# Gate/up pairs on a Trainium2 chip: the first product copied into the bank of the next ones

### What is the reference?

```python
# one core: x is [2048, 1024]; n = layernorm
def attn(x):
    bound = circ_conv(x, bind_key)
    hologram = decay_matrix @ bound      # d ** (t - s) for t >= s, d = sigmoid(decay)
    return x + gate * circ_corr(hologram, unbind_key)

x = x + n(attn(n(x)))
g = n(x) @ w_gate.T / 127      # hidden size 3072
u = n(x) @ w_up.T / 127
x = x + n((silu(g) * u) @ w_down.T / 127)
```

### Which lines change?

Before, ScalarE copied product 1 of each weight to an SBUF buffer U1, and VectorE added U1 to product 6 (U2), to products 6 and 7 (U3) and to products 6, 7 and 4. Now ScalarE copies product 1 from bank a into bank b, and products 6, 7 and 4 are accumulated on top of it there; ScalarE copies what stands in bank b to U2 after product 6 and to U3 after product 7. VectorE keeps two sums per weight ("c22" and "c12"), four in a pair, as tensor_tensor. The scale UPS moves from the sums to the four products for H, all now scalar_tensor_tensor. The order of the blocks, the rotation of the seven banks, and the signals that free them change accordingly. Down products wait for H of slices 22 and 23 only in front of those slices, and retrieval 5 waits for its columns one by one.

```diff
     def retrieve(t, fc, wait=None):
-                if fc == 0 and t == 5 and a == 0:
-                    e.wait_ge(*zt_v[1, 5])
+                if fc == 0 and t == 5 and a in (0, 3, 5):
+                    e.wait_ge(*zt_v[1, a])
...
     # TensorE, pair
             block(hf, k, 0, 1, a0, True, False)
...
-            e.wait_ge(*free[b0])
-            block(hf, k, 0, 6, b0, True, False)
             e.wait_ge(*free[c0])
             block(hf, k, 0, 5, c0, True, False)
             e.wait_ge(*free[a1])
             block(hf, k, 1, 1, a1, True, False)
+            e.wait_ge(*pair_copy[hf, k, "p1", 0])
+            block(hf, k, 0, 6, b0, False, False)
             e.wait_ge(*weight_sum[hf, k, 1, 4])
-            e.wait_ge(*free[b1])
-            block(hf, k, 1, 6, b1, True, False)
-            e.wait_ge(*u1_done[hf, k, 0])
-            block(hf, k, 0, 2, a0, False, True)
-            e.wait_ge(*part_done[hf, k, "u2", 0])
-            block(hf, k, 0, 7, b0, False, False)
             e.wait_ge(*free[c1])
             block(hf, k, 1, 5, c1, True, False)
-            e.wait_ge(*u1_done[hf, k, 1])
+            e.wait_ge(*pair_copy[hf, k, "p1", 1])
+            block(hf, k, 1, 6, b1, False, False)
+            block(hf, k, 0, 2, a0, False, True)
+            e.wait_ge(*pair_copy[hf, k, "u2", 0])
+            block(hf, k, 0, 7, b0, False, False)
             block(hf, k, 1, 2, a1, False, True)
-            e.wait_ge(*part_done[hf, k, "u2", 1])
+            e.wait_ge(*pair_copy[hf, k, "u2", 1])
             block(hf, k, 1, 7, b1, False, False)
+            e.wait_ge(*pair_copy[hf, k, "u3", 0])
+            block(hf, k, 0, 4, b0, False, True)
             e.wait_ge(*part_done[hf, k, "c22", 0])
             block(hf, k, 0, 3, c0, False, True)
-            block(hf, k, 0, 4, b0, False, True)
+            e.wait_ge(*pair_copy[hf, k, "u3", 1])
+            block(hf, k, 1, 4, b1, False, True)
             e.wait_ge(*part_done[hf, k, "c22", 1])
             block(hf, k, 1, 3, c1, False, True)
-            block(hf, k, 1, 4, b1, False, True)
...
     # TensorE, down
                 if fc == 0 and tl in (0, 4):
-                    e.wait_ge(*part_done[hf, 11, "h", 3 if tl == 0 else 1])
+                    e.wait_ge(*part_done[hf, 10, "h", 2])
...
                 for f in range(NH):
+                    if fc == 0 and tl in (0, 4) and f >= 22:
+                        e.wait_ge(*part_done[hf, 11, "h", (0 if f == 22 else 3) if tl == 0 else 2])
...
     # VectorE
         def part(hf, k, name, m, dst, bank, src):
-            e.scalar_tensor_tensor(dst[:], BK[bank], (1.0, UPS)[m], src[:], ALU.mult,
-                                   ALU.add).then_inc(*part_done.up(hf, k, name, m))
+            e.tensor_tensor(dst, BK[bank], src[:], ALU.add).then_inc(*part_done.up(hf, k, name, m))
         def h_part(hf, k, i, r, c, src):
             e.wait_ge(*silu_part[hf, k, i])
-            e.tensor_tensor((H, HB)[hf][2 * k + r][:, 512 * c:512 * c + 512], SILP[i][:], src[:],
-                            ALU.mult).then_inc(*part_done.up(hf, k, "h", i))
+            e.scalar_tensor_tensor((H, HB)[hf][2 * k + r][:, 512 * c:512 * c + 512], SILP[i][:], UPS, src,
+                                   ALU.mult, ALU.mult).then_inc(*part_done.up(hf, k, "h", i))
         def pair(hf, k):
...
+            h_part(hf, k, 0, 0, 0, BK[a1])
+            e.wait_ge(*pair_copy[hf, k, "u3", 0])
+            part(hf, k, "c22", 0, U3[0][:], c0, U3[0])
+            e.wait_ge(*pair_copy[hf, k, "u3", 1])
+            part(hf, k, "c22", 1, U3[1][:], c1, U3[1])
+            e.wait_ge(*part_done[hf, k, "c22", 1])
+            h_part(hf, k, 1, 1, 1, U3[1][:])
             e.wait_ge(*block_done[hf, k, 0, 3])
+            part(hf, k, "c12", 0, U2[0][:], c0, U2[0])
+            e.wait_ge(*block_done[hf, k, 1, 4])
+            h_part(hf, k, 3, 1, 0, BK[b1])
             e.wait_ge(*block_done[hf, k, 1, 3])
+            part(hf, k, "c12", 1, BK[c1], c1, U2[1])
+            e.wait_ge(*part_done[hf, k, "c12", 1])
+            h_part(hf, k, 2, 0, 1, BK[c1])
...
     # ScalarE, pair
+            def copy(name, m, dst, bank):
+                e.activation(dst, BK[bank], AF.Identity, bias=0.0, scale=1.0).then_inc(*pair_copy.up(hf, k, name, m))
...
+            for m, a, b in ((0, a0, b0), (1, a1, b1)):
+                e.wait_ge(*block_done[hf, k, m, 1])
+                e.wait_ge(*pair_free[hf, k, b])
+                copy("p1", m, BK[b], a)
+            for m, b in ((0, b0), (1, b1)):
+                e.wait_ge(*block_done[hf, k, m, 6])
...
+                copy("u2", m, U2[m][:], b)
             e.wait_ge(*block_done[hf, k, 0, 2])
             silu_of(0, BK[a0])
+            for m, b in ((0, b0), (1, b1)):
+                e.wait_ge(*block_done[hf, k, m, 7])
...
+                copy("u3", m, U3[m][:], b)
             e.wait_ge(*part_done[hf, k, "c22", 0])
             silu_of(1, U3[0][:])
+            e.wait_ge(*block_done[hf, k, 0, 4])
+            silu_of(3, BK[b0])
             e.wait_ge(*part_done[hf, k, "c12", 0])
             silu_of(2, U2[0][:])
-            e.wait_ge(*part_done[hf, k, "c21", 0])
-            silu_of(3, U1[0][:])
```

More of the change, by code:

```diff
@@ L173, in program @@
           dict(zip((5, 6, 7, 4), ((X2T, 1024, 512), (WGU[0], 512, 0), (WGU[1], 512, 0), (WGU[2], 512, 0)))))
-    U1 = [sbuf(f"u1{j}", 512, F32, 2048, o)[0] for j, o in enumerate((GOFF, VOFF[0]))]
-    U2 = [sbuf(f"u2{j}", 512, F32, 2048, o)[0] for j, o in enumerate((GOFF + 2048, VOFF[0] + 2048))]
+    U2 = [sbuf(f"u2{j}", 512, F32, 2048, o)[0] for j, o in enumerate((GOFF, VOFF[0]))]
     U3 = [sbuf(f"u3{j}", 512, F32, 2048, o)[0] for j, o in enumerate((X2SOFF, VOFF[1]))]
@@ L206, in program @@
         sig(n) for n in ("aconst", "xha", "zta", "sq", "sqx", "x2", "x2ta"))
-    silu_done, u1_done, silu_part, y_done = (sig(n) for n in ("silu", "u1", "silp", "y"))
+    silu_done, pair_copy, silu_part, y_done = (sig(n) for n in ("silu", "pcopy", "silp", "y"))
     p_const, rows, xh_p, weight_sum = (sig(n) for n in ("pconst", "rows", "xhp", "wsum"))
@@ L224, in program @@
         for k in PAIRS[hf]:
-            a0, b0, c0, a1, b1, c1, spare = ring
+            a0, b0, c0, a1, c1, b1, spare = ring
             PAIR_BANKS[hf][k] = ((a0, b0, c0), (a1, b1, c1))
-            ring = [spare, a0, a1, c0, b0, c1, b1]
+            ring = [a0, a1, b0, c0, b1, spare, c1]
+    pair_free = {}
+    for hf in range(2):
+        last = ({"pc": v_done[15, 1], "pc1": v_done[15, 1], "ps": zt_v[3, 5], "pa0": silu_done[30], "pa1": h_done[30],
+                 "pb0": silu_done[31], "pb1": h_done[31]} if hf == 0 else
+                dict(last, pc=y_done[6, 0], pc1=y_done[6, 0], pa0=y_done[7, 0], pa1=y_done[7, 0], pb0=y_done[5, 0], pb1=y_done[5, 0]))
+        for k in PAIRS[hf]:
+            (a0, b0, c0), (a1, b1, c1) = PAIR_BANKS[hf][k]
+            pair_free[hf, k, b0], pair_free[hf, k, b1] = last[b0], last[b1]
+            last.update({a0: silu_part[hf, k, 0], b0: silu_part[hf, k, 3], c0: part_done[hf, k, "c12", 0],
+                         a1: part_done[hf, k, "h", 0], b1: part_done[hf, k, "h", 3], c1: part_done[hf, k, "h", 2]})
     BK = {"pa0": PA[:, 0:512], "pa1": PA[:, 512:1024], "pb0": PB[:, 0:512], "pb1": PB[:, 512:1024],
@@ L449, in pair @@
             block(hf, k, 1, 1, a1, True, False)
+            e.wait_ge(*pair_copy[hf, k, "p1", 0])
+            block(hf, k, 0, 6, b0, False, False)
             e.wait_ge(*weight_sum[hf, k, 1, 4])
-            e.wait_ge(*free[b1])
-            block(hf, k, 1, 6, b1, True, False)
-            e.wait_ge(*u1_done[hf, k, 0])
-            block(hf, k, 0, 2, a0, False, True)
-            e.wait_ge(*part_done[hf, k, "u2", 0])
-            block(hf, k, 0, 7, b0, False, False)
             e.wait_ge(*free[c1])
             block(hf, k, 1, 5, c1, True, False)
-            e.wait_ge(*u1_done[hf, k, 1])
+            e.wait_ge(*pair_copy[hf, k, "p1", 1])
[3 more added lines that the diff above has]
+            block(hf, k, 0, 7, b0, False, False)
             block(hf, k, 1, 2, a1, False, True)
-            e.wait_ge(*part_done[hf, k, "u2", 1])
+            e.wait_ge(*pair_copy[hf, k, "u2", 1])
             block(hf, k, 1, 7, b1, False, False)
+            e.wait_ge(*pair_copy[hf, k, "u3", 0])
+            block(hf, k, 0, 4, b0, False, True)
             e.wait_ge(*part_done[hf, k, "c22", 0])
             block(hf, k, 0, 3, c0, False, True)
-            block(hf, k, 0, 4, b0, False, True)
+            e.wait_ge(*pair_copy[hf, k, "u3", 1])
+            block(hf, k, 1, 4, b1, False, True)
             e.wait_ge(*part_done[hf, k, "c22", 1])
             block(hf, k, 1, 3, c1, False, True)
-            block(hf, k, 1, 4, b1, False, True)
[L469 to L472, removed]
+            free[a0], free[b0] = silu_part[hf, k, 0], silu_part[hf, k, 3]
+            free[c0] = part_done[hf, k, "c12", 0]
+            free[a1], free[b1] = part_done[hf, k, "h", 0], part_done[hf, k, "h", 3]
```

(59 more changed lines are left out.)

### What does the profiler show before the change?

The page is one execution under the profiler, slowest core; times in us unless marked ns, Lnnn a source line. Parts: engine busy times, 40 slices in busy tenths (PEclk is TensorE's granted clock), DMA queues, the critical chain, the costliest instruction groups (busy, mean ns, idle before and its releaser), DMA issues.

```text
span 579.7 us, 8901 instructions; the slowest of 8 cores (576.9 to 579.7 us)
## 1 busy us (share of the span) xinstructions
PE 556.5 (96%) x2700; PEld 255.0 (44%) x2700; DVE 363.1 (63%) x566; ACT 187.2 (32%) x262; POOL 302.9 (52%) x464
## 2 busy tenths in 40 slices
PE   8788999999999999989999999999999998999995
PEld 3444444444444444434444444444444443444443
DVE  3886746677886578743233468888888886222223
ACT  3566752143323532322322322323333322001011
POOL 2676773457618599201012679899999850001010
PEclk9998999999999999999999999999999999999999
DMA  7996517298982597163137814446654400000101
GB/s 204 322 211 150 176 28 125 47 137 129 162 146 44 77 143 118 21 192 135 52 64 166 138 56 73 74 76 98 88 102 74 74 0 1 36 37 37 73 37 72
DMA packets 16654, 57.93 MB, mean 100 GB/s; under 512 B 2016, under 2 KB 3680, under 8 KB 15840
## 3 DMA queue, kind: packets, MB, share of 16 engines
q0 software_dynamic: 8544, 31.46, 35.1%
q1 hardware_dynamic: 7632, 25.70, 13.0%
q10 hardware_dynamic: 432, 0.20, 0.1%
HBM read 76.23 MB, written 12.58 MB: 153 GB/s over the span
## 4 chain that ended last, share of the span: by engine, by line
PE 86%; DVE 5%; issue 4%; POOL 2%; DMA 2%; ACT 0%; DVEq 0%; SPq 0%; POOLq 0%; ACTq 0%
PE pc L487 11%; PE pa L487 10%; PE pa L343 10%; PE pb L343 10%; PE pb L429 8%; PE pc L429 8%; PE pa L429 8%; PE pb L487 8%; PE psc L429 4%; PE pc L315 2%; DVE u L699 2%; DMA x<-xin 2%; PE pc L302 2%; PE pt L324 1%; PE pb L302 1%
## 5 line engine op out<-in xcount | busy, mean ns | idle before, releaser
L982 POOL TENSOR_SCALAR r<-mv 128x1 f32<-128x1 f32 x32 | 6.8, 214 | 183.4 <-DVE mv L766 165.3
L487 PE MATMUL pc<-wd,h 128*128 128x512 f16 x276 | 61.5, 379 | 4.2 <-DVE h L704 2.2
L487 PE MATMUL pa<-wd,h 128*128 128x512 f16 (+1 forms) x276 | 59.2, 371 | 0.0
L343 PE MATMUL pa<-x2t,wgu 128*128 128x512 f16 x256 | 58.8, 379 | 0.0
L343 PE MATMUL pb<-x2t,wgu 128*128 128x512 f16 x256 | 58.8, 379 | 0.0
L773 DVE SCALAR_TENSOR_TENSOR x<-v,gf,x 128x1024 f32<-128x1024 f32 (+2 forms) x18 | 22.5, 1261 | 40.3 <-ACT v L961 40.3
L487 PE MATMUL pb<-wd,h 128*128 128x512 f16 (+1 forms) x206 | 43.6, 368 | 0.0
L487 PEld LDWEIGHTS pc<-wd,h 128*128 128x128 f16 x276 | 26.7, 98 | 36.6 <-issue 5.2
L986 POOL TENSOR_TENSOR r<-r,nhf 128x1 f32<-128x1 f32 x64 | 36.9, 577 | 9.5
L699 DVE SCALAR_TENSOR_TENSOR u<-pa,u 128x512 f32<-128x512 f32 x52 | 35.0, 685 | 9.2 <-PE pa L429 7.7
L699 DVE SCALAR_TENSOR_TENSOR u<-pb,u 128x512 f32<-128x512 f32 x50 | 33.8, 684 | 10.2 <-PE pb L429 9.6
(11 more groups left out here) (216 smaller groups left out, 1035.2 us busy)
## 6 DMA issues: line engine op xcount, KB each, us to landing
wp<-wgu POOLq DMA_DIRECT2D x22, 512.0 KB, 8.7
x<-xin SPq DMA_DIRECT2D x16, 512.0 KB, 8.2
wgu<-wgu POOLq DMA_DIRECT2D x16, 512.0 KB, 8.6
out<-x SPq DMA_DIRECT2D x15, 512.0 KB, 2.7
wd<-wdt POOLq DMA_DIRECT2D x6, 1024.0 KB, 15.5
xsp<-x SPq DMA_DIRECT2D x8, 512.0 KB, 3.8
wa<-wgu POOLq DMA_DIRECT2D x8, 512.0 KB, 9.8
x<-xsp SPq DMA_DIRECT2D x8, 512.0 KB, 9.9
```

Source lines behind the costliest of these rows:

```text
L343: i = e.matmul(ten[:, 512 * half:512 * half + 512], WGU[wslot(f)][:, 1024 * half + 128 * d:1024 * half + 128 * d + 128], X2T[:, 1024 * d + ...
L487: i = e.matmul(down_place(t, lo, hi), (H, HB)[hf][f][:, 128 * tl:128 * tl + 128], WD[:, 1024 * f + lo:1024 * f + hi], start=(f == 0), stop ...
```

### How fast was the old version?

| what | value |
|---|---|
| time, median of 3 runs | 581.46 us (581.28 to 582.45) |
| profiled execution: its own time, and the span of its slowest core | 581.22 us, 579.7 us |
| TensorE (PE) busy | 556.5 us, 96% |
| VectorE (DVE) busy | 363.1 us, 63% |
| ScalarE (ACT) busy | 187.2 us, 32% |
| GpSimd (POOL) busy | 302.9 us, 52% |
| granted TensorE clock, all cores | 0.994 to 0.998 |
| sum on VectorE, PSUM plus SBUF to SBUF, 128x512 f32 (L699) | 0.683 to 0.688 us each |
| product H on VectorE from two SBUF operands (L704), second half | 1.22 and 1.55 us each, by group |
| copy on ScalarE, 128x512 f32 (L936) | 0.60 us each |
| window 362 to 487 us: PE, DVE, ACT, POOL busy | 124.1, 108.0, 39.8, 101.9 us |
| PE idle before retrieval L302 until DVE zt L530 | 1.9 us, once |

### Did it help?

The kernel now needs 1.3% less time.

The changed kernel took 574.46 us (median of 4 runs, 573.55 to 574.58), the kernel before 581.79 us beside it (4 runs): 7.3 us less. The ratio is 0.987, with a 95% interval of 0.9853 to 0.9887.

What follows compares the result with a forecast made beforehand. TensorE was taken to bound the gate/up stages, at 0.863 us a block. Gains 6.2 + 4.3 + 0.8 minus 4.2 made 7.1 us, cut to 6.5 for POOL's weight sums: 575.0 us, range 573.2 to 578.2.

Steps and rivals of the forecast that it cites:

- Retrieval 5: Start of the kernel: the finer wait hides at most five of eight matmuls of the 1.9 us wait, estimated 0.8 us.
- Down starts: Where down products begin: waits of 2.2 and 2.1 us for the last products h go, gaining 4.3 us.
- Waits inside the pairs: Gate/up stages of both halves: of 7.0 us TensorE waits for VectorE's late sums and products, about 6.2 come back.
- lost at their starts: Start of each half: TensorE waits for ScalarE's first copy, still behind older work; 2.3 and 1.9 us, 4.2 together.
- Whose waits they were: Gate/up stages: VectorE's late sums and products hold TensorE up, about 2.4 us in the first half, 4.6 in the second.
- GpSimd, forecast as a deduction of 0.6 us: Its weight sums stay 92% busy and can become the next wait, which lowers the gain from 7.1 to 6.5 us.
- The feared way to the slower side: Bank copies or tensor-tensor sums 0.6 us longer: 0.8 us lost in each of 16 pairs, about 588 us; slower 0.08.

### Why was the prediction right?

The forecast was 575.0 us; 574.46 was measured. The kernel got 7.3 us faster mainly because TensorE no longer waits for VectorE's late sums and products: 2.3 and 2.2 us at the starts of the down products, and about 3.8 us inside the second half's pairs, of which a new wait for ScalarE's first copy took 2.0 back. Retrieval 5 gave 1.0 us. In the first half's pairs 2.3 us went and 2.3 came. Point by point:

- **Down starts, forecast 4.3 us: right, and shown.** The down products waited for the last products h of the last pair. Waiting for them only in front of the 23rd and 24th hidden slice, in the kernel before and with nothing else changed, took it from 582.29 to 577.38 us, and the two stages were 4.5 us shorter. With the changed pairs the coarse wait would do nearly as well: put back, it cost 0.8 us. The two parts of the change remove the same gaps.
- **Waits inside the pairs, forecast 6.2 us back in both halves, and 4.2 us lost at their starts: right, in the sum and in its parts.** At 0.863 us a block the second half's pairs would need 145.0 us and the first half's 48.3. The second half's took 149.4 to 149.7 us without the gap behind them, and 147.7 after the change; of the 2.7 us left, 2.0 are the new wait at their start (the forecast had 1.9). So 3.7 to 4.0 us came back. The first half's took 50.8 us before and 50.8 to 50.9 after, on the cores at full clock: of 2.4 us of waits 0.2 were left, and 2.3 us of new wait at the start took their place, as forecast.
- **Whose waits they were: in the first half only half right.** The forecast put all of them down to VectorE. By the starts of the blocks, 1.2 of the 2.4 us before stood in front of blocks that need VectorE's sums, 0.6 in front of one that needed ScalarE's copy, and 0.6 in front of one that needed GpSimd's weight sums.
- **GpSimd, forecast as a deduction of 0.6 us: nothing of it came.** The forecast had its weight sums at 92% busy. That holds before (11.3 of 12.3 us in a late pair); after, it is 10.1 of 12.1 us, and no wait for GpSimd stands in the pairs. It stands behind the new wait, though. With ScalarE's first copies moved earlier, which took the kernel to 571.08 us, the second half's pairs fell to 146.1 us, but the first half's still took 50.7: TensorE then waits 1.9 us for the second pair's weight sums. So the price of the new wait was right, and yet in the first half it cannot be won back by ScalarE's order alone.
- **Retrieval 5, forecast 0.8 us: right.** Five matmuls now run under the wait, 1.0 us less up to the first pair in the median core. With the coarse wait put back alone that stage was 1.0 us longer again, and the time rose by 0.4 us.
- **TensorE's clock was not in the sum, and that it did not spoil it is luck.** Behind a wait of about 2 us some cores are granted 1.2 in place of 2.4 GHz for a few us and lose 1.7 us. Before, four of eight cores lost it behind the 1.9 us at retrieval 5 and two at a down start; after, none at either, and four at the new wait of 2.2 us in the first half. In the profiled executions the slowest core lost it once in both kernels, so there it hardly moved the difference. With the first copies moved earlier no core lost it there, and that is half of the 3.4 us that this brought. In "TensorE: Matmul & The Clock Gate", section "HAM oscillation — how this bites in real kernels", the Trainium skill says that an idle wait can send TensorE back to its slow clock, so that the next stretch starts cold. These traces agree, with 1.7 us for each time, though the waits of its example are longer than those here and only some of the cores fell.
- **The feared way to the slower side did not occur.** Copies from bank to bank took 0.58 us and sums as tensor-tensor operations 0.68 us, as the old forms did. The fear had the right place, though: one more sum of 0.68 us ahead of the first VectorE work of each pair made it 581.89 us, all of the gain, while six more behind its last work made it 574.72. So in the changed kernel it is not VectorE's load that sets the time, but the one or two operations between a TensorE block and the block that waits for them.

One term was not forecast: products h with both operands in SBUF. Before, three of four products in a pair were of that kind and took 1.22 and 1.55 us by group in the second half; after, only one is, at 1.17 us, and those with an operand in PSUM take 0.68. The Trainium skill says in "SBUF — State Buffer", section "SBUF: two separate sides", that a VectorE instruction with two SBUF inputs and a GpSimd instruction that reads SBUF lock each other out of a shared pair of ports. The trace agrees: with GpSimd idle, behind the last pair, the same product took 0.68 us. This is a rival to the six sums as the cause inside the pairs. In a late pair of the kernel before, the three products ran from 402.76 to 406.69 us, straight ahead of the sums for which TensorE then waited 0.17 us. At 0.68 us each they would have been done some 2 us sooner (an estimate from these rows), enough to end that wait without taking any sum away. No run separates the fewer sums, the cheaper products and the new order of blocks; that the three together removed these waits is what the traces show.

### What carries over to other kernels?

Count an operation by where it stands between a matmul and the matmul that waits for it, not by its engine's busy share: one sum at the tight place cost 7.4 us, six in an idle stretch 0.3. A wait for the last piece of a result belongs in front of the matmul that reads that piece, and not in front of the first; try that before a larger rewrite, for it was worth 4.5 us alone. Before you remove a wait at the start of a stage, read who comes next in that stage: with ScalarE's wait gone, the first half's pairs still took 50.7 us in place of 50.8, because GpSimd's weight sums were not ready.

### What did the runs show of the hardware?

- A single wait of 1.9 to 2.2 us left TensorE at the lower clock level on some cores and not on others of the same execution: four of eight behind 1.9 us (retrieval 5, kernel before), one of eight behind each of the down starts' 2.2 and 2.1 us (kernel before), four of eight behind 2.2 us (kernel after; six with the coarse down wait put back), none behind 0.9 us at retrieval 5, none behind the 1.8 us at the start of the second half, and none behind a wait of 1.9 us for GpSimd at 213 us in the kernel with early copies. Each time it cost 1.7 us. What tells the cores and the places apart is open.
- VectorE's product of two SBUF operands, 128x512 f16, took up to 1.64 us beside a GpSimd at work for 11.3 of 12.3 us, and 0.68 us with GpSimd idle; with one operand in PSUM it took 0.68 us beside GpSimd too.
- ScalarE wrote a copy from one PSUM bank to another in 0.58 us, and to SBUF in 0.60 us, for 128x512 f32, and TensorE added the next products on top of it.
